# Second cross-attention of a decoder: row sums of signs on ScalarE, distances in one pass, heads and tokens mixed through DRAM

### What does this kernel compute?

```python
b, s, e = q.shape; h = 16; d = e // h
Q = (q @ Wq.T + bq).reshape(b, h, s, d)       # no transpose: a head is 8 whole tokens
K = (k @ Wk.T + bk).reshape(b, h, s, d)
V = (v @ Wv.T + bv).reshape(b, h, s, d)
scores = jnp.einsum('bhqd,bhkd->bhqk', Q, K) / jnp.sqrt(d)
topk_scores, topk_idx = jax.lax.top_k(scores, 64)
probs = jax.nn.softmax(topk_scores, axis=-1)
attn = jnp.einsum('bhqk,bhqkd->bhqd', probs, gather(V, topk_idx))
out = attn.reshape(b, s, e) @ Wo.T + bo
x = _layernorm(x + out)
```

### What was edited?

- Signs: ScalarE takes the signs of each head in a pass of its own, negated, and lets the pass write its row sum into `signs`; VectorE's reduction of 128x516 elements goes. The absolute values (`dist`) go too.
- Side and distance: the chosen side is +0.5 or -0.5, and the scores carry a factor of 2 in place of 2^80. ScalarE writes side times score to SBUF (`v_side`, before a rectified copy in PSUM), and VectorE makes the distance of it by min(-2^80 v, v).
- The pair: one reduction to two values a head replaces two reductions to one; a narrow addition, the cut and the test of the pair are made from these.
- Mixing heads and tokens: the spread on GpSimd, the 16 matmuls and a copy on ScalarE go. SyncE stores the 128x128 normalised output into DRAM by heads, and loads it by tokens.
- Order: the count on TensorE goes ahead of the transposes of the probabilities; the transposed outputs get a bank of their own; the output transpose, its projection, the statistics, the inverse deviation and the final scaling come later, with one more slot (`NB + 1`) at the end of every queue.

```diff
 @block.sync
+    mixed = t.plus(-2)
+    if mixed.within(NB):
+        wait(sp, on_ready, mixed, 1, 1)
+        sp.dma_start(heads_first[mixed.index].rearrange("h q d -> q h d"),
+                     o_n[:].rearrange("p (h d) -> p h d", h=H)).then_inc(o_stored, 16)
+    done = t.plus(-3)
+    if done.within(NB):
+        wait(sp, x_ready, done, 1, 1)
+        sp.dma_start(out[done.index], x_new[:, done.par, :]).then_inc(stored[done.par], 16)
+    if mixed.within(NB):
+        wait(sp, o_stored, mixed, 16, 16)
+        wait(sp, ont_done, mixed.plus(-1), 1, 1)
+        tokens = heads_first[mixed.index].rearrange("h (a l) d -> (h a) (l d)", l=P // HD)
+        sp.dma_start(o_tok[:], tokens).then_inc(o_in[mixed.par], 16)
...
 @block.gpsimd
-    if q == 0 and prev2.within(NB):
-        spread_heads(prev2)
...
 @block.tensor
-    if q == 2 and prev2.within(NB):
-        transpose_on(prev2)
+    count_oks(*quad(t, q, -1))
     transpose_p(*quad(t, q, -2))
-    count_oks(*quad(t, q, -1))
-    if q == 1 and prev2.within(NB):
-        unscramble(prev2)
     if q == 2 and ahead.within(NB):
         transpose_v(ahead)
     if q == 2 and prev2.within(NB):
+        transpose_on(prev2)
+    if q == 3 and prev2.within(NB):
         project_out(prev2)
...
 @block.scalar
     for h in range(QH):
-        op = act.activation(U[:, P * h:P * h + P], S[j % 2][:, P * h:P * h + P], ACT.Relu,
+        op = act.activation(v_side[:, h, :], S[j % 2][:, P * h:P * h + P], ACT.Copy,
                             scale=side[:, j, h:h + 1])
...
-    act.activation(sign[:, j % 2, :, 0:P], by_head, ACT.Sign)
-    act.activation(s_sb[:, b.par, j, :, :], S[j % 2][:], ACT.Copy, scale=1.0 / BOOST)
-    act.activation(dist[:, j, :, :], by_head, ACT.Abs, scale=1.0 / BOOST).then_inc(s_copied, 1)
+    for h in range(QH):
+        act.activation(sign[:, j % 2, h, :], S[j % 2][:, P * h:P * h + P], ACT.Sign, scale=-1.0,
+                       accum_out=signs[:, j % 2, h:h + 1])
+    act.activation(s_sb[:, b.par, j, :, :], S[j % 2][:], ACT.Copy, scale=1.0 / TWICE)\
+        .then_inc(s_copied, 1)
...
 @block.vector
-    return own(dve.tensor_reduce(SIGNS, sign[:, j % 2], AX.X, ALU.add, negate=True))
...
-    dve.tensor_scalar(side[:, j, :], SIGNS, 1.0, -1.0, ALU.min, ALU.max).then_inc(side_ready, 1)
+    dve.tensor_scalar(side[:, j, :], signs[:, j % 2], 0.0, -0.5, ALU.is_gt, ALU.add)\
+        .then_inc(side_ready, 1)
...
+        v = v_side[:].rearrange("p h k -> p (h k)")
         ordered = own(dve.scalar_tensor_tensor(
-            out=y[:].rearrange("p h k -> p (h k)"), in0=U[:], scalar=-1.0,
-            in1=dist[:, q].rearrange("p h k -> p (h k)"), op0=ALU.mult, op1=ALU.subtract))
+            out=y[:].rearrange("p h k -> p (h k)"), in0=v, scalar=-FAR, in1=v,
+            op0=ALU.mult, op1=ALU.min))
...
-        own(dve.tensor_reduce(BOTH, two, AX.X, ALU.add))
-        summed = own(dve.tensor_reduce(farther[:], two, AX.X, ALU.min))
+        found = own(dve.tensor_reduce(two[:], pair[:], AX.X, ALU.add))
     if has_soon:
-        added = add_signs(after, n)
+        choose_side(after, n)
...
-        own(dve.scalar_tensor_tensor(out=cut[:, j, :], in0=BOTH, scalar=0.5, in1=side[:, j, :],
-                                     op0=ALU.mult, op1=ALU.mult))
-        apart = own(dve.scalar_tensor_tensor(out=APART, in0=farther[:], scalar=2.0 - NEAR,
-                                             in1=BOTH, op0=ALU.mult, op1=ALU.is_lt))
+        summed = own(dve.tensor_tensor(BOTH, two[:, :, 0], two[:, :, 1], ALU.add))
+        apart = own(dve.scalar_tensor_tensor(out=APART, in0=two[:, :, 1], scalar=1.0 - NEAR,
+                                             in1=two[:, :, 0], op0=ALU.mult, op1=ALU.is_lt))
...
-    if q == 2 and prev2.within(NB):
+    if q == 0 and prev3.within(NB):
+        apply(prev3)
+    if has_last:
+        settle(before, j)
+    if q == 3 and prev2.within(NB):
         statistics(prev2)
...
-slots(dve, slot, NB)
+slots(dve, slot, NB + 1)
```

More of the change, by code:

```diff
@@ L1086, in pivot_attention @@
     NB = x.shape[0]
+    heads_first = nc.dram_tensor(f"{name}_heads_first", (NB, H, P, HD), F32, kind="Internal").ap()
     ROUNDS = topk // 8
@@ L1089, in pivot_attention @@
     LIST = 16
-    BOOST = float(2.0 ** 80)
+    TWICE = 2.0
+    FAR = float(2.0 ** 80)
     NEAR = float(2.0 ** -20)
@@ L1108, in pivot_attention @@
         pick = sb("pick", [P, H, 32])
-        rowmask = sb("rowmask", [P, H])
-        place = sb("place", [P, 4, 32])
         count_to = sb("count_to", [P, LIST])
@@ L1126, in pivot_attention @@
         s_sb = sb("s", [P, 2, NQ, QH, P])
-        sign = sb("sign", [P, 2, QH, P + 1])
-        dist = sb("dist", [P, NQ, QH, P])
+        sign = sb("sign", [P, 2, QH, P])
+        signs = sb("signs", [P, 2, QH])
+        v_side = sb("v_side", [P, QH, P])
         side = sb("side", [P, NQ, QH])
@@ L1132, in pivot_attention @@
         pair = sb("pair", [P, QH, 2, LIST])
-        farther = sb("farther", [P, QH])
+        two = sb("two", [P, QH, 2])
         settled = sb("settled", [P, QH])
@@ L1146, in pivot_attention @@
         o_n = sb("o_n", [P, P])
-        o_x = sb("o_x", [P, H, H, HD])
         o_tok = sb("o_tok", [P, P])
@@ L1157, in pivot_attention @@
         PT = c.banks[2]
-        U = c.banks[3]
         PROJ = c.banks[4]
@@ L1161, in pivot_attention @@
         SMALL = c.banks[6]
+        OT = c.banks[3]
         Y = c.banks[7]
@@ L1168, in pivot_attention @@
         K_SUM = SMALL[:, 140:140 + NQ]
-        SIGNS = SMALL[:, 144:144 + QH]
         OKS = SMALL[0:1, 148:148 + QH]
@@ L1188, in pivot_attention @@
         ot_done = sem("ot_done")
-        r_done = sem("r_done")
+        o_stored = sem("o_stored")
+        o_in = [sem("o_in0"), sem("o_in1")]
         ont_done = sem("ont_done")
@@ L1201, in pivot_attention @@
         o_copied = sem("o_copied")
-        otok_ready = sem("otok_ready")
         oT_ready = sem("oT_ready")
@@ L1223, in pivot_attention @@
         p_ready = sem("p_ready")
-        ox_ready = sem("ox_ready")
         var_ready = sem("var_ready")
@@ L1229, in pivot_attention @@
         N_SET_ACT = 2
-        N_SET_POOL = 8
-        N_SET_DVE = 6
+        N_SET_POOL = 6
+        N_SET_DVE = 1
         with nc.Block() as block:
@@ L1254, in slot @@
                         sp.dma_start(x_res[:, t.par, :], x[t.index]).then_inc(res_in[t.par], 16)
[L1255 to L1260, removed]
+                slots(sp, slot, NB + 1)
                 for par in range(2):
@@ L1268, in _, with keep_top @@
                 pool.memset(pick[:], 0.0).then_inc(set_pool, 1)
-                pool.memset(place[:], 0.0).then_inc(set_pool, 1)
                 pool.memset(near[:], 0.0).then_inc(set_pool, 1)
-                pool.iota(count_to[:], pattern=[[2, LIST]], base=0, channel_multiplier=0,
+                pool.iota(count_to[:], pattern=[[1, LIST]], base=0, channel_multiplier=0,
                           allow_small_or_imprecise_dtypes=True).then_inc(set_pool, 1)
-                pool.memset(sign[:], 1.0).then_inc(set_pool, 1)
-                pool.wait_ge(set_pool, 7)
+                pool.wait_ge(set_pool, 5)
                 pool.memset(v_pad[:, :, :, HD:HD + 1], 1.0).then_inc(set_pool, 1)
-                def keep_top(b, j):
+                def keep_top(b, j, normed=None):
                     if not b.within(NB):
+                        if normed:
+                            inverse_std(normed)
                         return
@@ L1302, in block_keys @@
                                        bcast(c.groupmask[:], 2, P), ALU.mult).then_inc(kbd_ready, 1)
[L1304 to L1309, removed]
                 def inverse_std(b):
@@ L1327, in slot @@
                             block_keys(ahead, q - 1)
-                        keep_top(*quad(t, q, -1))
-                        if q == 2 and prev2.within(NB):
-                            inverse_std(prev2)
-                slots(pool, slot, NB)
+                        keep_top(*quad(t, q, -1), prev2 if q == 3 and prev2.within(NB) else None)
+                slots(pool, slot, NB + 1)
             @block.tensor
@@ L1416, in transpose_o, with transpose_on @@
                     wait(pe, o_copied, b, 1, 1)
-                    wait(pe, x_ready, b.plus(-1), 1, 1)
[L1418 to L1433, removed]
+                    wait(pe, on_ready, b.plus(-1), 1, 1)
+                    for j in range(NQ):
+                        mm = pe.transpose(OT[:, P * j:P * j + P], o_raw[:, j, :], c.ident[:])
+                    mm.then_inc(ot_done, 1)
+                def transpose_on(b):
+                    wait_par(pe, o_in, b, 16)
+                    wait(pe, x_ready, b.plus(-1), 1, 1)
                     pe.transpose(Y[:, 0:P], o_tok[:], c.ident[:]).then_inc(ont_done, 1)
@@ L1469, in slot @@
                             transpose_o(prev)
-                slots(pe, slot, NB)
+                slots(pe, slot, NB + 1)
             @block.scalar
@@ L1475, in _ @@
```

(59 more changed lines are left out.)

1 line of the change is left out of this document (removed).

### What did one profiled run look like?

How to read it: one execution, slowest core, us unless ns; L and a number is a source line. 1 busy time by engine, 2 the same in 40 slices (tenths; PEclk the granted TensorE clock), 3 DMA queues, 4 the chain that set the end, 5 groups by cost and what they waited for, 6 DMA issues and landing times. The chain is left out here.

```text
span 3217.1 us, 76929 instructions
## 1 busy us (share of the span) xinstructions
PE 2449.4 (76%) x26169; PEld 1533.2 (48%) x26169; DVE 2525.8 (79%) x11106; ACT 1753.7 (55%) x4872; POOL 2102.2 (65%) x2550
## 2 busy tenths in 40 slices
PE   5666766676679998899889996666666666654898
PEld 2333333333346665677656664444444444433676
DVE  7999999999837677677646665888888888895676
ACT  3444444444336664455456664777777777753444
POOL 5777777777635555455545553888888888866465
PEclk8878778778769998899979997888889888875899
DMA  2000000000001111000010000000000000001000
GB/s 63 8 8 9 8 8 8 8 8 8 6 21 29 29 29 40 4 7 7 10 46 21 21 21 19 9 13 13 13 11 13 14 13 12 12 9 31 4 10 14
DMA packets 88206, 51.63 MB, mean 16 GB/s; under 512 B 15890, under 2 KB 83108, under 8 KB 87716
## 3 DMA queue, kind: packets, MB, share of 16 engines
q1 hardware_dynamic: 87716, 45.89, 4.9%
HBM read 33.25 MB, written 12.60 MB: 14 GB/s over the span
## 5 line engine op out<-in xcount | busy, mean ns | idle before, releaser
L457 POOL TENSOR_SCALAR L_attn_keep<-L_attn_s,L_attn_top 128x128 f32<-128x128 f32 x512 | 298.7, 601 | 229.6 <-DVE L_attn_top L873 229.6
L2105 POOL TENSOR_TENSOR L_ffn_hid_lo<-L_ffn_hid,L_ffn_hid_hi 128x512 fp32r<-128x512 f32 x216 | 278.8, 1291 | 240.2 <-ACT L_ffn_hid_hi L2182 240.0
L1286 POOL TENSOR_SCALAR L_xattn_keep<-L_xattn_s,L_xattn_cut 128x128 f32<-128x128 f32 x512 | 299.1, 602 | 157.6 <-DVEq L1639 156.8
L612 PE MATMUL bank<-ident,L_attn_p 128*128 128x128 f32 x1024 | 182.5, 307 | 212.3 <-POOL L_attn_p L461 212.2
L873 DVE MAX8 L_attn_top<-L_attn_work 128x8 f32<-128x128 f32 x1536 | 331.3, 277 | 0.0
L612 PEld LDWEIGHTS bank<-ident,L_attn_p 128*128 128x128 f32 x1024 | 134.5, 156 | 354.9 <-POOL L_attn_p L461 344.3
L1400 PE MATMUL bank<-ident,L_xattn_p 128*128 128x128 f32 x512 | 98.7, 324 | 234.3 <-POOL L_xattn_p L1291 233.9
L882 DVE MATCH_REPLACE8 L_attn_work<-L_attn_top,L_attn_work 128x128 f32<-128x128 f32 x1024 | 270.4, 274 | 0.0
L2242 DVE TENSOR_TENSOR L_ffn_prod<-L_ffn_silu,bank 128x512 f32<-128x512 f32 x216 | 148.3, 686 | 147.4 <-PE bank L2120 134.3
L2192 ACT ACTIVATE L_ffn_silu<-bank 128x512 f32<-128x512 f32 x216 | 129.1, 598 | 233.8 <-PE bank L2120 231.9
L766 ACT ACTIVATE L_attn_s<-bank 128x512 f32<-128x512 f32 x128 | 76.4, 597 | 262.7 <-PE bank L597 262.5
(11 more groups left out here) (339 smaller groups left out, 8118.3 us busy)
## 6 DMA issues: line engine op xcount, KB each, us to landing
x_after<-L_attn_x_new SPq DMA_DIRECT2D x64, 64.0 KB, 1.5
L_xattn_x_tok<-x_after SPq DMA_DIRECT2D x64, 64.0 KB, 1.9
L_xattn_kv_tok<-in_ctx_dram SPq DMA_DIRECT2D x64, 64.0 KB, 1.9
L_xattn_x_res<-x_after SPq DMA_DIRECT2D x64, 64.0 KB, 1.8
x_after<-L_xattn_x_new SPq DMA_DIRECT2D x64, 64.0 KB, 1.5
L_ffn_x_all<-x_after SPq DMA_DIRECT2D x16, 256.0 KB, 4.5
L_attn_x_tok<-in_x_dram SPq DMA_DIRECT2D x32, 64.0 KB, 1.9
L_attn_x_res<-in_x_dram SPq DMA_DIRECT2D x32, 64.0 KB, 1.8
```

Source lines behind the costliest of these rows:

```text
L457: op = pool.tensor_scalar(keep[:, h, :], s_sb[:, j, h, :], least, None, ALU.is_ge)
L612: mm = pe.transpose(PT[j % 2][:, P * h:P * h + P], p_sb[:, j, h, :], c.ident[:])
L1286: op = pool.tensor_scalar(keep[:, h, :], s_sb[:, b.par, j, h, :], cut[:, j, h:h + 1], None, ALU.is_ge)
L2105: pool.tensor_tensor(hid_lo[:, n % 2, :], hid[:, n % 2, :], hid_hi[:, n % 2, :].bitcast(F32), ALU.subtract).then_inc(hid_lo_ready, 1)
```

### What were the times without the change?

| | |
|---|---|
| time, median of 3 runs | 3211.73 us (3210.09 to 3225.99) |
| the profiled execution: time, span | 3218.79 us, 3217.1 us |
| busy, share of the span: TensorE | 2449.4 us, 76% |
| VectorE | 2525.8 us, 79% |
| ScalarE | 1753.7 us, 55% |
| GpSimd | 2102.2 us, 65% |
| mean granted clock of TensorE | 0.857 |

### Faster or slower?

Change in run time: -4.9%.

The changed kernel takes 3057.0 us, the median of 4 runs (3055.2 to 3068.7), against 3214.7 us of the kernel before beside it: a ratio of 0.951 (95% interval 0.949 to 0.953), some 158 us less.

The account below looks back on a forecast made before the run. VectorE was taken to bound the second cross-attention. Savings of 90 us of its work and 30 us of waits, less 5 us for an added slot, made 115 us; forecast 3097 us, 8 times in 10 between 3055 and 3148.

Parts of the forecast that it names:

- VectorE bounds the stage.: Second cross-attention, 932 of 3217 us: VectorE sets the time, busy 804 us against 664 ScalarE, 742 GpSimd, 613 TensorE.
- The sum on VectorE, 90 us for the signs and the pair.: VectorE's 128 steps: sign sum and second pair reduction go, a narrow addition comes; 82 to 101 us saved, 90 taken.
- The waits, 61 us, of which half was expected back.: VectorE's waits for TensorE's count and the projected output, 29 and 32 us over the stage; 30 us expected back.
- ScalarE as the next bound: If sums doubled ScalarE's four 128-column passes, it would gain 176 us, reach some 840 us and bind; saving 60 to 70.
- The upper end: Top of the forecast range, set by the case of ScalarE binding through doubled passes: about 3147 us.
- The store and the load being late: Strongest way to end slower: they land late, TensorE's queue stands 5 us in each of 32 batches, 160 us: 3257 us.
- The added slot at the end, 5 us.: End of the queues: the one added slot costs some 5 us.

### Why was the prediction right in its direction and missed the path?

The forecast was 3097 us, with 3055 to 3148 us as its range; the kernel took 3057.0 us. Direction and range held, the range by 2 us; the saving was 158 us, not 115, and it came about in another way. That the range held is luck in part: 65 us at the branch on VectorE's queue were left out, and so were 31 us that other operations cost it more.

**The main cause.** In the kernel before VectorE did not run at its own pace. Two paths through other engines held it. In every step the count of the settled rows, on which VectorE branches, stood in TensorE's queue behind the transposes of the masked probabilities, and these waited for GpSimd, which waited for VectorE's last cut. In the long step this made VectorE wait once a batch, behind the spread on GpSimd (20 waits in 81 steps); with the shorter step it would wait in nearly every one. In every batch the output went from VectorE through a spread of 3.7 us on GpSimd, 16 matmuls, copies and a projection back to VectorE's statistics. The change cuts the first by putting the count ahead of the transposes, shortens the second by the store and the load, which also takes the spread out of GpSimd's way to the mask, and takes work and idle time from VectorE. For the idle time at the branch the runs show that it is worth time only with the paths cut:

- With the count put back behind the transposes the changed kernel lost some 100 us (ratio 0.982 to the kernel before, against 0.951), and VectorE waited 71.8 us of 480 for it, in 69 of 72 steps.
- The store and the load alone, in the kernel before, gave 47 us (ratio 0.986), with the count still behind the transposes. VectorE's wait for it fell from 18.5 us in 81 steps to 0.9 in 85, so at the old step it came with the spread.
- In the kernel before, the count ahead of the transposes alone gave some 5 us (0.998), the branch behind the second list alone nothing (1.0005), both together 8 us (0.998).
- In the changed kernel the same place of the branch is worth 44 us, and the reduction of the signs 64 us.
- In the changed kernel a spread and 16 matmuls on constants cost 92 us; some 78 of them are VectorE's distance pass, which has both its sources in SBUF there and stands still under the spread, so this does not price the spread of the kernel before.

So the parts do not add up: undone one at a time they cost 44, 64 and 100 us, more than the whole 158, and done alone in the kernel before those tried give 0, 5 and 47. The new order of the statistics and of the final scaling, and the signs alone in the kernel before, were not tried.

**"VectorE bounds the stage."** This is the step that failed, in that VectorE was only the busiest engine: 86% of the stage. Of the other 128 us, 57 were waits on the two paths and 57 idle time at the branch. With the branch moved alone in the kernel before, the idle time turned into longer waits: in 580 us of the stage the 36 us of idle time ahead of the second list went, and the waits for the count and for the projected output grew from 37 to 79 us.

**The sum on VectorE, 90 us for the signs and the pair.** The sign reduction's 76 us are gone from VectorE's queue, and with the reduction put back the kernel lost 64 us. The pair gave 3 us and not the 14 that its rows promised, as the one reduction that stays holds its place for 0.28 us. Not seen at all were 23 us that the place of the cut takes more, and 8 us of the distance and the side. The place of the cut now has both sources in SBUF; with one of them put back into PSUM it fell from 328 to 150 ns, and the kernel took 3046.1 us.

**The waits, 61 us, of which half was expected back.** By the idle time over the 127 steps they fell from 57 to 31 us, against 30 expected. That was a fair size for the rows and a wrong reading of the move: the count's new place is worth what VectorE would wait without it once its step is short, some 100 us, and not what it waited in the long step.

**What was left out.** The trace of the kernel before showed 57 us of idle time ahead of the second list, put down to "issue", and the diff moves the branch from ahead of that list to behind it. The forecast has no term for it. It took 65 us out of VectorE's queue; back in its old place it cost the changed kernel 44 us.

**ScalarE as the next bound.** The upper end assumed that giving sums would double the four passes. From the start of the first to the start of the copy that follows, the four passes with their reads take 1.00 us, and so do the four passes without sums ahead of them:

```profile
2277.80 1.14 ACT L1484 ACTIVATE L_xattn_v_side<-bank,L_xattn_side 128x128 f32<-128x128 f32 x4
2278.80 0.30 ACT L1495 ACTIVATE L_xattn_sign<-bank 128x128 f32<-128x128 f32 x1
...
2279.80 0.66 ACT L1497 ACTIVATE L_xattn_s<-bank 128x512 f32<-128x512 f32 x1
```

So these rows show no cost of the sums in ScalarE's queue. ScalarE is busy for 652 of 782 us, and VectorE waits little for it, some 10 us in the stage.

**The store and the load being late.** This way to end slower, 5 us in each batch, did not come about. They land after 3.6 and 1.9 us, and TensorE waits for the load in one batch of 32, the last, 5.9 us at the end of the stage.

**The added slot at the end, 5 us.** No such cost shows: from the last distance pass to the end of the profiled execution there are 290 us after and 299 before.

### What carries over to other kernels?

Before counting what an operation saves on the busiest engine, follow that engine's own waits back: an operation that needs nothing of a slow engine still waits for it if it stands in a third engine's queue behind one that does. The rows of the old kernel size a wait only for the old step; a part that cuts a loop has to be sized by the loop at the new, shorter step. Idle time put down to "issue" next to a read of a value and a branch is a term of the sum whenever the diff moves the branch; what it is worth hangs on the engine's other waits, here 44 us in the changed kernel and nothing in the kernel before.

### What did the runs show of the hardware?

A VectorE operation with both sources in SBUF stood still while GpSimd ran one that reads SBUF. In the changed kernel the place of the cut, 128x4 elements, took 1.11 us and ended with GpSimd's product:

```profile
2282.35 1.27 POOL L1302 TENSOR_TENSOR L_xattn_p<-L_xattn_p,L_xattn_keep 128x512 f32<-128x512 f32 x1
2282.54 1.11 DVE L1574 TENSOR_TENSOR bank<-L_xattn_signs,L_xattn_side 128x4 f32<-128x4 f32 x1
```

With one source in PSUM it took 150 ns in the mean. Under a spread of 3.71 us on GpSimd the 128x512 distance pass took 2.78 us with both sources in SBUF; with one in PSUM, in the kernel before, none of the 128 took over 0.69 us, under the spread or not. The Trainium skill, "SBUF — State Buffer", section "Who interferes with whom", says that a VectorE instruction with two SBUF inputs contends with a GpSimd instruction that reads SBUF, and that one with at most one SBUF input, outside the two-port modes, does not; these rows agree on both counts. It works the other way too: GpSimd's comparison with the cut, 601 ns in the mean before and never over 613, takes 688 after and up to 1162, and each of the 118 that took over 700 ns ran beside the distance pass.

A read of a value with a branch on it cost VectorE about half a microsecond of idle time where the next operation stood right behind it (57 us in 126 times), and next to nothing where four operations of 0.2 us each stood ahead of it in the queue.
